# The routing plan on VectorE, its chunks split over two places of a step

**Profile.** The page is one execution under the profiler, slowest core; times in us unless marked ns, Lnnn a source line. Parts: engine busy times, 40 slices in busy tenths (PEclk is TensorE's granted clock), DMA queues, the critical chain, the costliest instruction groups (busy, mean ns, idle before and its releaser), DMA issues.

```text
span 1588.3 us, 23987 instructions
## 1 busy us (share of the span) xinstructions
PE 1278.2 (80%) x6922; PEld 1132.0 (71%) x6923; DVE 936.2 (59%) x1759; ACT 448.4 (28%) x795; POOL 618.9 (39%) x532
## 2 busy tenths in 40 slices
PE   2678879949998248878778999287889999999980
PEld 1244445649998248668778999287889999999980
DVE  8986879868883869545566444033444444444445
ACT  8555540046662057221111111011111111111110
POOL 4221110000000000570003746688898781665885
PEclk8698999979999669978899999698999999999995
DMA  7055540020000010683224976676766663555558
GB/s 256 1 210 207 219 160 0 1 87 33 33 0 1 18 67 1 213 268 118 80 89 180 406 257 222 200 214 209 218 216 226 211 217 118 178 178 157 180 167 309
DMA packets 102917, 243.21 MB, mean 153 GB/s; under 512 B 12827, under 2 KB 48147, under 8 KB 102100
## 3 DMA queue, kind: packets, MB, share of 16 engines
q1 hardware_dynamic: 57796, 104.20, 21.1%
q10 hardware_dynamic: 38672, 106.97, 18.5%
q0 software_dynamic: 6400, 31.46, 5.6%
HBM read 156.80 MB, written 85.78 MB: 153 GB/s over the span
## 4 chain that ended last, share of the span: by engine, by line
PE 32%; POOL 9%; DMA 8%; issue 5%; DVE 4%; POOLq 1%; SPq 0%; ACT 0%; ACTq 0%; DVEq 0%
PE banks L1452 17%; PE banks L1471 9%; POOL w_lo L1292 6%; POOL w_hi L1276 2%; PE banks L1439 2%; DMA wu<-in_gWu 2%; PE banks L1392 2%; DMA base_dram<-wu 1%; DMA raw<-in_gWu 1%; PE banks L1460 1%; PE banks L1412 1%; DMA wu<-y_dram,place_i 1%; DMA wu<-in_gWd 1%; DVE wu L1853 0%; DMA raw<-in_gWd 0%
## 5 line engine op out<-in xcount | busy, mean ns | idle before, releaser
L1452 PE MATMUL banks<-w_hi,x_hi 128*128 (+1 forms) x828 | 298.8, 361 | 54.4 <-POOL w_lo L1292 54.4
L1452 PE MATMUL banks<-w_lo,x_hi 128*128 (+1 forms) x828 | 286.0, 345 | 0.0
L1452 PE MATMUL banks<-w_hi,x_lo 128*128 (+1 forms) x828 | 285.5, 345 | 0.0
L1582 ACT CAST x_hi<-banks 128x384 fp32r<-128x384 f32 x140 | 67.1, 480 | 695.3 <-PE banks L1439 215.9
L733 PE MATMUL ps_o<-h,weights 128*128 x1200 | 191.6, 324 | 47.8 <-DVE weights L812 42.3
L733 PEld LDWEIGHTS ps_o<-h,weights 128*128 128x128 f32 x1200 | 187.6, 201 | 51.8 <-issue 51.7
L1292 POOL TENSOR_TENSOR w_lo<-wu,w_hi 128x768 fp32r<-128x768 f32 x108 | 199.2, 1845 | 24.6 <-DMA raw<-in_sWd 3.8
L1452 PEld LDWEIGHTS banks<-w_hi,x_hi 128*128 128x128 f32 x828 | 163.0, 197 | 56.0 <-issue 56.0
L1292 POOL TENSOR_TENSOR w_lo<-raw,w_hi 128x768 fp32r<-128x768 f32 x54 | 99.7, 1846 | 166.0 <-PE banks L1452 96.9
L1452 PEld LDWEIGHTS banks<-w_lo,x_hi 128*128 128x128 f32 x828 | 162.9, 197 | 0.0
L1452 PEld LDWEIGHTS banks<-w_hi,x_lo 128*128 128x128 f32 x828 | 162.1, 196 | 0.0
(11 more groups left out here) (228 smaller groups left out, 2202.1 us busy)
## 6 DMA issues: line engine op xcount, KB each, us to landing
list_dram<-h ACTq DMA_DIRECT2D x5, 4608.0 KB, 13.9
wu<-list_dram ACTq DMA_DIRECT2D x52, 384.0 KB, 3.7
y_dram<-wu ACTq DMA_DIRECT2D x48, 384.0 KB, 2.7
wu<-in_gWg SPq DMA_DIRECT2D x64, 192.0 KB, 3.5
wu<-in_gWu SPq DMA_DIRECT2D x64, 192.0 KB, 4.1
wu<-in_gWd SPq DMA_DIRECT2D x32, 384.0 KB, 3.3
y_dram<-h ACTq DMA_DIRECT2D x5, 1536.0 KB, 17.2
z_t<-shift_dram SPq DMA_DIRECT2D x6, 1280.0 KB, 6.4
```

The source lines that it names most:

```text
L1452: last = nc.tensor.matmul(ps[:, 0:I], rows[b][:, k, :], piece(buffer, w, k, which * I, I), start=(k == 0 and m == 0), stop=(k == KD - 1 an ...
L1582: nc.scalar.copy(x_hi[b][:, 3 * part:3 * part + 3, :], ps_x[:, 0:I]).then_inc(x_hi_ready, 1)
```

**Old kernel.**

| | before |
|---|---|
| time, median of 3 runs | 1591.0 us (1590.33 to 1591.43) |
| profiled execution, its time | 1590.04 us |
| profiled execution, its span | 1588.3 us |
| TensorE matmuls, busy | 1278.2 us (80%) |
| VectorE, busy | 936.2 us (59%) |
| GpSimd, busy | 618.9 us (39%) |
| granted TensorE clock, 740 to 760 us | 0.85 |
| granted TensorE clock, 760 to 780 us | 1.00 |
| 18 up matmuls (L1452) of step 1, from 738.22 us | 5.28 us |
| 18 up matmuls (L1452) of step 3, from 768.79 us | 3.15 us |
| output sum (L1853) of step 0 starts | 729.95 us |
| output sum (L1853) of step 9 starts | 866.68 us |

**Reference program.**

```python
logits = x @ router_w.T + router_b
scores = sigmoid(logits)
sfc = scores + corr_bias                       # 16 experts in 4 groups
group_scores = top_k(sfc.reshape(-1, 4, 4), 2)[0].sum(-1)
# the best 2 groups are kept, and of their experts the best 4
idx = top_k(where(score_mask > 0, sfc, 0.0), 4)[1]
w = scores[idx] / (scores[idx].sum() + 1e-20) * 2.5
...
h = silu(x @ gWg[e] + gbg[e]) * (x @ gWu[e] + gbu[e])   # 768 -> 384
out_e = h @ gWd[e] + gbd[e]                             # 384 -> 768
moe_out = sum over the chosen e of w[e] * out_e
hs = silu(x @ sWg + sbg) * (x @ sWu + sbu)              # shared, 768 -> 768
shared = hs @ sWd + sbd
```

**Change tried.**

`ranks` is divided into `compare` (two comparisons) and `rank_sums` (three operations on their results), `count_tiles` into `sum_tiles` and `count_tiles`. `plan(v)` becomes `plan_within(v)`, called between the low part of the inner values and the up bias, and `plan_at_end(v)`, called where `plan(v)` was. The plan now ends in step 9, not 8.

```diff
-                def ranks(values, n, first, out, tiles=T):
...
+                def compare(values, n, tiles=T):
+
+                    gt, eq = compared(n, tiles)
                     mine = values.unsqueeze(3).to_broadcast([P, tiles, n, n])
                     other = values.unsqueeze(2).to_broadcast([P, tiles, n, n])
                     V.tensor_tensor(gt, other, mine, ALU.is_gt)
                     done(V.tensor_tensor(eq, other, mine, ALU.is_equal))
+
+                def rank_sums(n, first, out, tiles=T):
+
+                    gt, eq = compared(n, tiles)
                     done(V.tensor_tensor(eq, eq, first.unsqueeze(1).to_broadcast([P, tiles, n, n]), ALU.mult))
                     done(V.tensor_tensor(gt, gt, eq, ALU.add))
                     done(V.tensor_reduce(out, gt, AX_X, ALU.add))
...
                     rest_of_inner(v)
+                    if planned is not None:
+                        planned()
                     inside(v + 1, 1 - b, following)
                     finish()
...
-                def plan(v):
+                def plan_within(v):
 
                     if v == 0:
                         score_groups()
+                    elif v < COUNT_AT:
+                        compare_scores(v - 1)
+                    elif v == COUNT_AT:
+                        sum_tiles()
+                    elif v == COUNT_AT + 1:
+                        lay_out()
+                    elif v == COUNT_AT + 2:
+                        number(0)
+                    elif v == COUNT_AT + 3:
+                        number(2)
+                    elif v == COUNT_AT + 4:
+                        pick(1)
+                    elif v == COUNT_AT + 5:
+                        pick(3)
+
+                def plan_at_end(v):
+
+                    if v == 0:
                         keep_groups()
                     elif v < COUNT_AT:
                         choose(v - 1)
                     elif v == COUNT_AT:
                         count_tiles()
                     elif v == COUNT_AT + 1:
-                        lay_out()
                         weigh()
                     elif v == COUNT_AT + 2:
-                        number(0)
                         number(1)
                     elif v == COUNT_AT + 3:
-                        number(2)
                         pick(0)
                     elif v == COUNT_AT + 4:
-                        for k in range(1, CHOSEN):
-                            pick(k)
+                        pick(2)
+                    elif v == COUNT_AT + 5:
                         list_places()
...
-                         widened=PIECES + KD if last else None)
-                    plan(v)
+                         widened=PIECES + KD if last else None, planned=lambda: plan_within(v))
+                    plan_at_end(v)
```

More of the change, by code:

```diff
@@ L1695, in _, with compared @@
                 V = nc.vector
-                def ranks(values, n, first, out, tiles=T):
-                    gt, eq = (x[:, 0:tiles, :, :].rearrange("p t i j -> p t (i j)")[:, :, 0:n * n]
-                              .rearrange("p t (i j) -> p t i j", i=n) for x in (ahead, tied))
+                def compared(n, tiles):
+                    return (x[:, 0:tiles, :, :].rearrange("p t i j -> p t (i j)")[:, :, 0:n * n]
+                            .rearrange("p t (i j) -> p t i j", i=n) for x in (ahead, tied))
+                def compare(values, n, tiles=T):
+                    gt, eq = compared(n, tiles)
                     mine = values.unsqueeze(3).to_broadcast([P, tiles, n, n])
@@ L1727, in keep_groups @@
                 def keep_groups():
-                    ranks(group_score[:, :, :], 4, before4[:, :, :], group_next[:, :, :])
+                    compare(group_score[:, :, :], 4)
+                    rank_sums(4, before4[:, :, :], group_next[:, :, :])
                     done(V.tensor_scalar(group_kept[:, :, :], group_next[:, :, :], 2.0, None, ALU.is_lt))
@@ L1735, in _, with compare_scores @@
                 parts = [slice(0, 4), slice(4, 7), slice(7, T)]
+                def compare_scores(n):
+                    p = parts[n]
+                    compare(biased[:, p, :], EXPERTS, p.stop - p.start)
                 def choose(n):
                     p = parts[n]
-                    ranks(biased[:, p, :], EXPERTS, before[:, :, :], rank[:, p, :], p.stop - p.start)
+                    rank_sums(EXPERTS, before[:, :, :], rank[:, p, :], p.stop - p.start)
                     V.scalar_tensor_tensor(out=chosen[:, p, :], in0=rank[:, p, :], scalar=float(CHOSEN),
@@ L1760, in number, with sum_tiles @@
                     done(V.tensor_reduce(nth[:, p, :], tied[:, p, :, :], AX_X, ALU.add))
-                def count_tiles():
+                def sum_tiles():
                     done(V.memset(earlier[:, 0, :], 0.0))
@@ L1766, in count_tiles @@
                         done(V.tensor_tensor(earlier[:, t + 1, :], tallies[:, 1, t, :], earlier[:, t, :], ALU.add))
+                def count_tiles():
                     done(V.tensor_tensor(filled[:, :, :], earlier[:, T, :].unsqueeze(2).to_broadcast([P, EXPERTS, T]),
@@ L1833, in inside, with step @@
                     dve.wait_ge(inner_ready, AHEAD + v + 1)
-                def step(v, b, following, finish, widened=None):
+                def step(v, b, following, finish, widened=None, planned=None):
                     rest_of_rows(v + 2, b, 0)
```

**Estimate beforehand.** TensorE waiting on VectorE's plan chunks bounds steps 0 to 9, GpSimd the expert stage. Pauses 26 us plus clock 7 us give 33, less 1 us: 1591 - 32 = 1559 us, range 1552 to 1568.

**Outcome.** Run time went down by 1.7%.

| | before | after |
|---|---|---|
| time, median | 1590.91 us (1590.33 to 1591.43, 4 runs) | 1563.26 us (1558.43 to 1567.59, 4 runs) |
| ratio | | 0.9828, interval 0.9806 to 0.985 |
| profiled execution, its time | 1590.04 us | 1560.66 us |
| profiled execution, its span | 1588.3 us | 1558.9 us |
| up bias ahead of the first chunk starts | 719.50 us | 724.50 us |

The kernel is 27.7 us faster by the medians, 29.4 us by the profiled spans. A second series of runs of the same two kernels gave 1592.59 us (1584.99 to 1596.62, 7 runs) and 1560.52 us (1559.05 to 1563.27, 4 runs), ratio 0.9801, interval 0.976 to 0.9842.

What follows compares the result with a forecast made beforehand.

Steps and rivals of the forecast that it cites:

- The mechanism: Steps 0 to 9: TensorE waits for x_lo, written only after VectorE's chunk; half moved before the up bias, about 2.8 us free.
- The pauses left: TensorE stalls remaining in steps 0, 1, 2, 3 and 5 after the change, 6 us in all, 3.5 in step 3.
- the pauses removed: TensorE's waits for x_lo (26.1 us) and for chosen experts (5.6 us), 31.7 us cut to 6, a gain of 26 us.
- The clock: TensorE running slower after pauses in the plan's steps: an estimated 10 us lost, 7 us expected back.
- the sign of a slow clock: Step 1: after pauses of this length TensorE runs slower, 18 matmuls in 5.28 us where 3.15 to 3.16 is usual.
- less 1 us: After the plan: list of rows a step later but earlier in time, GpSimd's expert start after pass 19; 1 us taken off.
- The way to slower: VectorE's idle time before the up bias is not free, moved halves (23 us) paid in full: about 1595 us, slower 0.02.

**Why the prediction was right, and which of its terms were mis-sized.**

**The mechanism was right.** The forecast said that TensorE waited for x_lo because VectorE first finished a chunk of the plan, and that half a chunk put in the idle time before the up bias would cost nothing. The main cause of the gain is this: x_lo no longer stands behind a whole chunk in VectorE's order, and TensorE's waits for it fell from 23.6 to 2.5 us. In the stage of the plan TensorE's idle time in all fell from 29.8 to 7.1 us and its matmuls, at a higher clock, from 117.3 to 108.9 us, which makes 31.2 us of the stage; the run as a whole is 27.7 us faster (1590.91 to 1563.26 us), and 32.1 us in a second series (1592.59 to 1560.52 us). The up bias of step 3, once the compares stood before it, still left the output sum waiting 0.91 us for TensorE. With the compares of three steps done twice there, 6.0 us more of VectorE, the stage was 3.4 us longer, and the three steps took 1.97, 0.88 and 0.90 us more: some 2.8 us per step are free and the rest is paid, as forecast.

**The pauses left were right, the pauses removed were mis-sized.** The forecast had 6 us left of 31.7, as 0.7, 1.0, 0.45, 3.5 and 0.35 us in five steps; the trace has 0.58, 1.07, 0.52, 3.45 and 0.38. By the matmuls' own waits it was 6.0 of 28.9, by the weight loads' waits 8.7 of 31.7. The remainder was worked out as the matmuls see it and taken off a total as the weight loads see it. So 25.7 us were forecast for this term and 22.8 measured, as idle time of TensorE.

**The clock was under-sized.** Of an estimated 10 us, 7 were to come back; 8.4 did. The part that stayed is behind the pause of 3.45 us in step 3, where TensorE waits for the choice of experts; of the next up product 18 matmuls took 4.66 us for 3.12 to 3.15. The mean granted clock of the stage rose from 0.91 to 0.97, the two levels being 1.2 and 2.4 GHz. The Trainium skill (TensorE: Matmul & The Clock Gate, Part 1) says that the slow state is the default and that activity releases it; the matmuls behind that pause agree, with 4.66 us. The forecast also took pauses of some 3 us as the sign of a slow clock, and there the runs differ: in the kernel before, matmuls were slow behind one pause of 2.20 us and not behind one of 3.25.

**The gain went through, less 1 us.** The forecast took 1 us off for what follows. From step 9 to step 19 the changed kernel took 0.8 us more, since the scatter now ends after ScalarE asks for the lists: step 16 took 2.6 us more, and steps 12 to 14 together 2.1 less. With the list one step earlier this part was 0.9 us shorter and the stage 0.6 longer. GpSimd's start into the experts is released by TensorE's pass 19 as before and moved from 960.2 to 934.8 us.

**What the sum did not have.** Two terms were not in it. The profiled execution of the changed kernel came into the stage 5.0 us late, which arose in the edge stage (about the first 240 us), in which the clock between 60 and 80 us was 0.61 for 0.83; this stage is the same code in both kernels. And from the output sum of step 19 on it was 4.0 us quicker (611.1 for 615.1 us), most of it in the first half of the experts. All variants of the change were quicker there than the one profile of before, but by differing amounts; why isn't known. The account closes: + 5.0 - 31.2 + 0.8 - 4.0 = - 29.4 us of span. Forecast 1559, measured 1563.26 and 1560.52 us: both inside 1552 to 1568. That the 5.0 us and the 4.0 us nearly cancel is chance, and so in part is the stage's 31.2 us for 33: pauses forecast 2.9 us too high stand beside a clock forecast 1.4 us too low.

**The way to slower did not come about.** It held that the idle time is not free since the up bias releases what TensorE needs. Its number does not follow from its terms: 1591 less the pauses of 31.7 us, with 23 us paid and 6 left, is 1588 us, and the slower clock that would make it 1595 has no size there. A whole chunk of up to 6 us before the up bias, and nothing at the end, gave 1560.68 us, beside 1560.52 us for the split. But the first theory of one allowance of 4.7 us for a step, wherever the work stands, fell with it: the stage was 4.9 us longer than with the split and the waits for x_lo 11.2 us for 5.0. ScalarE rounds the next tile only after the output sum, and VectorE idles 1.19 us for it, which only work behind the sum can use. So splitting matters: each half fills a gap of its own. The profiled run came out level since it had come into the stage 5.6 us earlier (718.89 for 724.50 us), at a higher clock in the edge stage, and took 1.7 us less from step 9 to step 19; it lost 1.4 us of that behind step 19. Whether the runs without a profile were level for the same reason is not shown.

**What to carry to other kernels.**

An engine that is 60% busy on average can still hold the bottleneck at one point of each step; list its idle gaps there with what ends each, and cut added work to the gaps' sizes. Time in a gap that waits for another engine is free only for work that doesn't delay that engine: here 2.8 us ahead of the output sum, 1.2 us behind it, and 0.8 us of the bottleneck's own slack that either may use. And sum the pauses before and after in one measure: the weight load's wait and the matmul's wait for the same thing differed by 2.5 us before and after.

**What the runs showed of the hardware.**

With the compares done twice, TensorE's pauses for x_lo grew to up to 3.0 us and its matmuls in the stage took 108.54 us, where they took 108.91 us with pauses for x_lo of at most 1.1 us; the clock did not fall for them. Behind the pause of 3.45 us for the choice, which the plain split has in step 3, the 18 matmuls of the next product took 4.66 us instead of 3.12 us. But the length of a pause alone did not decide it. In the kernel before, TensorE's first matmuls were slow behind a pause of 2.20 us and at full speed behind one of 3.25 us (start, length, operation, idle time before it):

```profile
801.00 0.90 PE L1439 MATMUL banks<-ident,wu 128*128 128x128 f32 x3 [2.20 <-DVE x_lo L1810]
...
816.31 0.55 PE L1439 MATMUL banks<-ident,wu 128*128 128x128 f32 x3 [3.25 <-DVE x_lo L1810]
```

With each chunk whole in the gap before the up bias, nine matmuls behind a pause of 1.85 us took 0.52 us or more each, where 0.33 us is usual:

```profile
734.52 0.55 PE L1439 MATMUL banks<-ident,wu 128*128 128x128 f32 x3 [1.85 <-DVE x_lo L1826]
...
735.74 0.52 PE L1452 MATMUL banks<-w_lo,x_hi 128*128 128x384 f32 x1
```

What else decides it is not shown.

The clock in an early stretch of the same code differed from program to program, between 0.60 and 0.85, and with it the start of the changed stage by up to 6 us, which is a fifth of this change's gain; which of the two moves the other is not shown. The Trainium skill (TensorE: Matmul & The Clock Gate, Part 1) says that the number of slow matmuls at a kernel's start varies from run to run; two profiles of one program agreed here (0.61 and 0.60), so that no run here shows that for one program.
